# Perceiver block on one core: another opening and order of loads, context turning of all batches on TensorE, context and FFN steps in smaller pieces

**Profile.** One profiled execution on the slowest core, in us unless ns is written; L12 is line 12 of the kernel. 1 busy time (PEld: TensorE's weight loads), 2 busy tenths in 40 slices (PEclk: granted clock), 3 DMA queues, 4 the chain that ended last, 5 costly groups with the idle time before them and its releaser, 6 DMA issues.

```text
span 507.1 us, 11579 instructions
## 1 busy us (share of the span) xinstructions
PE 443.9 (88%) x4654; PEld 324.6 (64%) x4654; DVE 371.5 (73%) x850; ACT 328.9 (65%) x398; POOL 310.0 (61%) x180
## 2 busy tenths in 40 slices
PE   4777799999959999999999988999799998755754
PEld 4643267777727677677777756777577766653544
DVE  3646987779837677998768696879778887646464
ACT  2436468886727899667779965787677877532323
POOL 1103766667746977967698675776498886805100
PEclk9758899999979999999999998999999999996679
DMA  8941959999998999999999999799979999950000
GB/s 268 300 100 32 174 100 184 165 164 165 174 212 154 143 186 197 188 163 205 192 167 185 214 205 188 134 194 207 214 156 200 215 209 195 204 77 1 1 1 22
DMA packets 287133, 81.80 MB, mean 161 GB/s; under 512 B 275127, under 2 KB 284136, under 8 KB 286952
## 3 DMA queue, kind: packets, MB, share of 16 engines
q1 hardware_dynamic: 285224, 78.71, 86.8%
q10 hardware_dynamic: 1856, 2.36, 1.4%
HBM read 11.58 MB, written 0.26 MB: 23 GB/s over the span
## 4 chain that ended last, share of the span: by engine, by line
PE 37%; DMA 18%; DVE 13%; ACT 11%; POOL 8%; issue 6%; SPq 5%; ACTq 0%; POOLq 0%; DVEq 0%
PE ps L1024 36%; DMA ring<-ph 7%; DMA ring<-pl 6%; POOL pl L329 5%; ACT pw L454 4%; DVE mx L749 3%; SPq L256 3%; ACT ph L461 3%; DMA cs<-in_Wo 2%; SPq L260 2%; DMA cs<-cs 2%; POOL ln_col L337 1%; ACT cx L474 1%; DVE absorb L796 1%; DMA cs<-in_w 1%
## 5 line engine op out<-in xcount | busy, mean ns | idle before, releaser
L329 POOL TENSOR_TENSOR pl<-pw,ph 128x1024 f16<-128x1024 f32 x128 | 275.6, 2175 | 131.5 <-ACT ph L461 109.0
L1024 PE MATMUL ps<-ring,cs 128*128 128x128 f16 (+1 forms) x3200 | 191.6, 226 | 9.8 <-POOL ring L364 3.2
L749 DVE TENSOR_REDUCE mx<-ps 128x1 f32<-128x1024 f32 x128 | 154.5, 1221 | 54.0 <-PE ps L1024 51.4
L1024 PEld LDWEIGHTS ps<-ring,cs 128*128 128x128 f16 (+1 forms) x3200 | 182.6, 100 | 14.5 <-POOL ring L364 4.1
L454 ACT ACTIVATE pw<-ps,negm 128x1024 f32<-128x1024 f32 x128 | 135.4, 1110 | 86.0 <-DVE negm L752 85.9
L1024 PE MATMUL ps<-cs,qh 128*128 128x512 f16 x512 | 148.8, 392 | 12.8 <-DMA cs<-cs 6.1
L461 ACT ACTIVATE ph<-pw 128x1024 f16<-128x1024 f32 x128 | 128.1, 1054 | 8.9 <-DMA ring<-ph 8.9
L1024 PEld LDWEIGHTS ps<-cs,qh 128*128 128x128 f16 x512 | 48.5, 100 | 69.9 <-issue 17.9
L1024 PE MATMUL ps<-cs,ql 128*128 128x512 f16 x256 | 79.2, 392 | 0.0
L1024 PEld LDWEIGHTS ps<-cs,ql 128*128 128x128 f16 x256 | 25.7, 101 | 32.5 <-issue 4.0
L765 DVE COPY osb<-ps 128x128 f32<-128x128 f32 x64 | 18.3, 286 | 24.1 <-PE ps L1024 23.2
(11 more groups left out here) (187 smaller groups left out, 318.9 us busy)
## 6 DMA issues: line engine op xcount, KB each, us to landing
cs<-in_w SPq DMA_DIRECT2D x8, 512.0 KB, 4.6
cs<-in_Wkv ACTq DMA_DIRECT2D x1, 1024.0 KB, 7.6
cx<-in_ctx SPq DMA_DIRECT2D x2, 512.0 KB, 11.3
ring<-ph SPq DMA_TRANSPOSE x64, 5.1
ring<-pl SPq DMA_TRANSPOSE x64, 4.6
cs<-in_Wq ACTq DMA_DIRECT2D x1, 512.0 KB, 4.4
cs<-in_Wo ACTq DMA_DIRECT2D x1, 512.0 KB, 10.7
rowb<-in_spread SPq DMA_DIRECT2D x1, 388.0 KB, 8.2
```

The lines of the kernel that those rows point to most:

```text
L329: G.tensor_tensor(pl[:, i % 2, keys], pw[:, unit % 4, :], ph[:, i % 2, keys], ALU.subtract).then_inc(S("pl_ready"), 1)
L749: V.tensor_reduce(mx[:, i % 2, half:half + 1], REGION[unit % 3], op=ALU.max, axis=AX_X, negate=True).then_inc(S("max_read"), 1)
L1024: return T.matmul(o, a, b_, start=start, stop=stop, **k)
```

**Timings so far.**

| what | value |
|---|---|
| median of 3 runs | 509.09 us (505.37 to 509.11) |
| profiled execution, own time | 509.23 us |
| its span | 507.1 us, 11579 instructions, mean granted clock 0.928 |
| PE / PEld busy | 443.9 us (88%) / 324.6 us (64%) |
| DVE / ACT / POOL busy | 371.5 / 328.9 / 310.0 us |
| DMA packets | 287133, 81.80 MB |
| chain that ended last | PE 37%, DMA 18%, DVE 13%, ACT 11%, POOL 8%, issue 6%, SPq 5% |

**Task.**

```python
xn = _ln(x, ln1_s, ln1_b); cn = _ln(context, lnc_s, lnc_b)      # x 4x128x128, context 4x2048x128
q = xn @ Wq; k, v = jnp.split(cn @ Wkv, 2, axis=-1)             # 16 heads of 64, plus one null key/value
sim = jnp.einsum('bhid,bhjd->bhij', q * scale, k)
attn = jax.nn.softmax(jnp.where(mfull, sim, max_neg), axis=-1)
out = _ln(merge(jnp.einsum('bhij,bhjd->bhid', attn, v)) @ Wo, lno_s, lno_b)
x = x + out
x = x + _L0_attn_ref(_layernorm(x))       # 16 heads of 8, rope, squared causal scores
x = x + _L0_ffn_ref(_layernorm(x))        # x_attn, then 8 experts of 128x512 and 512x128, gelu
```

**Patch.** Opening: the loads change their order and queues (Wkv in two halves, context 0 in two halves on two queues, token order `(p t)` in place of `(t p)`, so the mask needs no turning). Wo, the value side, `c0` and `awT` move behind head 0 and head 3. The normalising of context 0 is shared by VectorE, ScalarE and GpSimd. Context 0 is turned by TensorE (`turn_first`) and context 1 in `turn_tiles`; `rotate` goes. Score units 0 to 7 use two regions of PSUM. The pieces between heads are cut smaller and stand at other heads. The FFN weights are loaded in 16 loads of 256 KB in place of 8 of 512 KB, the first four in heads 1 to 7.

```diff
+        def region(unit):
+            return REGION[unit % 2 if unit < 8 else unit % 3]
-        TURNS = (26, 27, 28, 29, 41, 42, 43, 44)
+        TURNS = (12, 13, 14, 15, 25, 27, 29, 31, 41, 43, 45, 47)
+        NORMS = {1: {6: (0, 4), 7: (4, 8), 8: (8, 9), 9: (9, 13), 10: (13, 16)}, ...}
+        CASTS = {1: (8, 11), 2: (23, 27), 3: (39, 43)}
...
         @block.sync
+            sp.dma_start(wkv[:, 0:H * DH], Wkv[:, 0:H * DH]).then_inc(S("wk_in"), 16)
...
-            def rotate(b, lo):
...
-                sp.dma_start_transpose(
-                    c_of(b, 2 + lo), c_of(b, lo).rearrange("p t d -> p (t d)")).then_inc(...)
+            LOADS = (1, 3, 5, 7, 24, 26, 28, 30, 37, 39, 41, 43, 46, 48, 50, 52)
             for i in range(NHEADS):
                 turn_hi(i)
                 turn_lo(i)
-                if i == 11:
-                    rotate(1, 0)
-                elif i == 13:
-                    rotate(1, 1)
-                elif i in (35, 37, 47, 49, 51, 53, 55, 57):
-                    load_weights((35, 37, 47, 49, 51, 53, 55, 57).index(i))
+                if i in LOADS:
+                    load_weights(LOADS.index(i))
...
         @block.gpsimd
+            gp.wait_ge(S("c_scale"), 1)
+            for t in range(13, JT):
+                last = G.tensor_scalar(cx[:, t, :], cx[:, t, :], mv[:, t, 0:1], rmask[:, t:t + 1],
+                                       op0=ALU.subtract, op1=ALU.mult)
-                if i in (2, 17, 33):
+                if i in (5, 19, 35):
                     ln_columns(i // H + 1)
...
         @block.scalar
-            act.dma_start(wkv, Wkv).then_inc(S("wkv_in"), 16)
+            act.dma_start(cx[:, 0:JT // 2, :],
+                          ctx_in[0].rearrange("(p t) d -> p t d", p=P)[:, 0:JT // 2, :]).then_inc(S("ctx_in0a"), 16)
+            act.dma_start(wkv[:, H * DH:], Wkv[:, H * DH:]).then_inc(S("wv_in"), 16)
             act.dma_start(wo, Wo.rearrange("(t p) n -> p t n", p=P)).then_inc(S("wo_in"), 16)
...
         @block.tensor
-            pe.wait_ge(S("nvb"), 1)
-            pe.wait_ge(S("wo_summed"), 1)
-            pe.wait_ge(S("aw_in"), 16)
...
-            pe.wait_ge(S("c0_ready"), 2)
             for odd in range(2):
                 ...
                 last.then_inc(S("absorb_mm"), 1)
...
+            def turn_first(part, half, bank):
+                for t in range(8):
+                    last = T.transpose(ps[:, bank, :].bitcast(F16)[:, t * P:(t + 1) * P],
+                                       c_of(0, part)[:, 8 * half + t, :], ident16[:, :])
+                last.then_inc(S("turn0_mm"), 1)
...
             def scores(i):
                 ...
-                if i % H == 0 and b < 2:
-                    pe.wait_ge(S("cTh_in"), 16 * (b + 1))
-                    pe.wait_ge(S("cTl_in"), 16 * (b + 1))
+                if i == 0:
+                    pe.wait_ge(S("turn0_act"), 1)
+                    pe.wait_ge(S("turn0_dve"), 2)
                 elif i % H == 0:
-                    pe.wait_ge(S("turned"), 4 * b - 4)
+                    pe.wait_ge(S("turned"), 4 * b)
                 for half in range(2):
                     unit = 2 * i + half
-                    if unit >= 3:
+                    if unit == 1:
+                        pe.wait_ge(S("c0_lo"), 2)
+                        pe.wait_ge(S("ql_ready"), 1)
+                        turn_first(1, 1, 2)
+                        pe.wait_ge(S("turn0_dve"), 3)
+                        pe.wait_ge(S("ql_ready"), 2)
+                    elif 2 <= unit < 8:
+                        pe.wait_ge(S("p32_ready"), unit - 1)
+                    elif unit == 8:
+                        pe.wait_ge(S("ql_ready"), 8)
+                    elif unit > 8:
                         pe.wait_ge(S("p32_ready"), unit - 2)
...
                 if i == 0:
-                    pe.wait_ge(S("ql_ready"), 2)
-                    value_output(1, PAIR6)
+                    pe.wait_ge(S("absorb_rest"), 2)
+                    query(2, 4)
+                    value_transposed()
+                    pe.wait_ge(S("nvb"), 1)
+                    pe.wait_ge(S("wo_summed"), 1)
+                    mm(ps[:, 5, 0:P], nvb[:, :], wo_sum[:, 0, :]).then_inc(S("c0_mm"), 1)
                 elif i < 3:
+                    pe.wait_ge(S("c0_ready"), 1)
+                    pe.wait_ge(S("ql_ready"), 2 * i + 1)
+                    query(2 * i + 1, 4)
+                    query(2 * i + 2, 5)
+                    value_output(i - 1, PAIR6)
...
```

More of the change, by code:

```diff
@@ L153, in build @@
         mhalf = sb("mhalf", [P, JT])
+        exp_warm = sb("exp_warm", [P, 1])
         stats_b = sb("stats_b", [P, JT, 6])
@@ L260, in turn_lo, with load_weights @@
                 sp.dma_start_transpose(pT[:, i % 3, 1], pl[:, i % 2, :]).then_inc(S(f"plT{i % 2}"), 16)
-            def load_weights(k):
+            def load_weights(n):
+                k, half = n // 2, n % 2
+                if k < 2:
+                    sp.wait_ge(S("c0_lo"), 2)
+                elif k < 4:
+                    sp.wait_ge(S("w_lo"), 2 * (k - 1))
+                else:
+                    sp.wait_ge(S("o_mm"), 2 * H)
+                dst = raw_of(k)[:, 512 * half:512 * half + 512]
                 if k < 4:
-                    sp.wait_ge(S("o_mm"), 2 * H)
+                    sp.dma_start(dst, w1[n]).then_inc(S(f"w_in{k % 4}"), 16)
                 else:
[L266 to L278, removed]
+                    sp.dma_start(dst.rearrange("p (t n) -> p t n", t=FT),
+                                 w2[n - E].rearrange("(t p) n -> p t n", p=P)).then_inc(S(f"w_in{k % 4}"), 16)
+            LOADS = (1, 3, 5, 7, 24, 26, 28, 30, 37, 39, 41, 43, 46, 48, 50, 52)
             for i in range(NHEADS):
@@ L428, in _ @@
[L428 to L432, removed]
+            root("c", sd[:, :], mv[:, :, 1], 1)
+            even, odd = (by_parity(psf[:, 2048:4096])[:, k] for k in range(2))
+            absorb4 = absorb[:, :, :].rearrange("p (j o) d -> p o j d", o=2)
+            null3 = nullm[:, :].rearrange("p (j o) -> p o j", o=2)
@@ new lines, in _, with norm_first @@
+            act.wait_ge(S("absorb_mm"), 1)
+            A.activation(absorb[:, 0, 1:P], even[:, 0, 1:P], ACT.Copy).then_inc(S("absorb0"), 1)
+            act.wait_ge(S("c_scale"), 1)
+            def norm_first(t0, t1):
+                for t in range(t0, t1):
+                    last = A.activation(cx[:, t, :], cx[:, t, :], ACT.Identity, bias=nmr[:, t:t + 1], scale=rmask[:, t:t + 1])
+                last.then_inc(S("c0_normed"), 1)
+            norm_first(8, 11)
+            act.wait_ge(S("absorb_mm"), 2)
@@ L531, in _ @@
                     null_exps(i // 4)
[L532 to L539, removed]
+                if i == 1:
+                    query_hi(4, 5, 2)
+                    value_output(0, PAIR6)
+                elif i == 2:
+                    query_hi(6, 5, 3)
+                    value_output(1, PAIR6)
+                elif i == 3:
+                    act.wait_ge(S("awT_mm"), 1)
+                    A.activation(awT[:, :], ps[:, 7, :], ACT.Copy).then_inc(S("awT_ready"), 1)
+                for b, when in NORMS.items():
+                    if i in when:
+                        norm_tiles(b, *when[i])
+                for b, when in CASTS.items():
+                    if i in when:
+                        hi_tiles(b, when.index(i))
+                if i in (14, 16, 30, 32, 46, 48, 57, 59):
+                    weight_hi((14, 16, 30, 32, 46, 48, 57, 59).index(i))
+                elif i == 55:
                     squares_of(0)
@@ L634, in _ @@
+            step(V.tensor_copy(c_of(0, 0)[:, :, 0:1], mless[:, 0:JT].unsqueeze(2)))
+            dve.wait_ge(S("ctx_in0a"), 16)
+            for t in range(JT // 2):
+                step(V.bn_stats(stats[:, t, :], cx[:, t, :]))
             settle()
+            for t in range(JT // 2):
+                step(V.bn_aggr(mv[:, t, :], stats[:, t, :]))
             dve.wait_ge(S("wkT_raw"), 1)
             V.tensor_scalar(wkT[:, :, 0:1], wkT[:, :, 0:1], -1.0, nk4[:, 0:1], op0=ALU.mult, op1=ALU.add).then_inc(S("wkT_ready"), 1)
-            dve.wait_ge(S("ctx_in0"), 32)
@@ L687, in query_both @@
                 dve.wait_ge(S("g_mm"), h + 1)
-                V.tensor_scalar(of_head(qh[:, :], h), four(ps[:, bank, :]), qbias[:, 0:1], None,
-                                op0=ALU.add).then_inc(S("qh_ready"), 1)
-                query_lo(h, bank)
-            query_lo(0, 2)
+                step(V.tensor_scalar(of_head(qh[:, :], h), four(ps[:, bank, :]), qbias[:, 0:1], None, op0=ALU.add))
+                settle()
+                V.scalar_tensor_tensor(out=of_head(ql[:, :], h), in0=four(ps[:, bank, :]), scalar=qbias[:, 0:1],
+                                       in1=of_head(qh[:, :], h), op0=ALU.add, op1=ALU.subtract).then_inc(S("ql_ready"), 1)
+            for t in range(JT // 2):
```

(144 more changed lines are left out.)

310 lines of the change are left out of this document (139 added, 171 removed).

**After the run.** The edit saved 3.7% of the run time.

| what | before | after |
|---|---|---|
| median, first comparison | 508.74 us (4 runs) | 488.51 us (488.09 to 493.11, 4 runs) |
| ratio of the times | | 0.9633, 95% interval 0.9591 to 0.9676 |
| median, later comparison, other runs | 508.60 us (7 runs) | 494.19 us (492.90 to 494.61, 4 runs), ratio 0.9698, interval 0.9628 to 0.9767 |
| profiled execution, own time / span | 509.23 / 507.1 us | 488.71 / 487.0 us |

The kernel became faster, by 3.7% and 3.0% in two comparisons.

The account below looks back on a forecast made before the run. TensorE was taken to bound the head loop at 5.49 us a head in full stretches. Terms of 5, 5.5 and 5 us summed to 15.5: 509.1 to 493.6, rounded to 493.5 us, range 482 to 504.

Parts of the forecast that it names:

- the opening: Before the head loop: first scores about 9 us earlier, some of it given back; net minus 5 us.
- The border of batches 0 and 1: Between batches 0 and 1: 5.61 us DMA-transpose wait and 2.5 us low clock go, less turning steps; net minus 5.5.
- Smaller pieces: Rest of the loop: spread steps and earlier weight loads give back half of some 10 us idle; net minus 5.
- The other side: Heads 0 to 3 stretched beyond the opening's saving, ring transposes delayed in every batch: 513 us; chance of slower 0.05.
- The tail behind the loop: Behind the head loop: it was to stay as it was.

**Why the prediction was right, and where its terms were off.**

Forecast was 493.5 us (minus 15.5); measured were 488.5 us (minus 20.2) in one comparison and 494.2 us (minus 14.4) in a second. That the second lies within 1 us of the forecast is in part luck: in its profile the opening gained 0.9 us up to head 4 where 5 were forecast, and heads 16 to 63 gained 9.3 where 5 were forecast. The main cause of the gain is that TensorE, which bounds the head loop at 5.49 us a head, no longer stands still (and then restarts at the low clock) at a few places of the loop. Between the starts of heads 11 and 63 the profiles fell from 317.8 to 301.0 us. Undoing three parts together (context 1 turned by DMA, coarse steps for batch 3 and the first output norm, late FFN weights) brought it back to 313.3 us, and the kernel from 494.2 to 502.3 us.

**The border of batches 0 and 1: right in mechanism, near in size.** The prediction said that the 5.61 us wait for the DMA transpose and 2.5 us of low clock go, for about 0.6 us in each of four turning steps, net 5.5 (its own terms give 5.7). Heads 11 to 16 took 6.5 us less; a turning head takes 5.94 us instead of 5.49, so a step costs 0.45. With the DMA transposes put back alone, a wait of 5.20 us and matmuls of 1.01 us a pair returned, and 5.9 us in those heads. The transpose was late by its place in SyncE's list: its input was ready 10.0 us before it was issued in that run; an earlier place was not tried. Of what this transpose cost, about a third was not the wait but the clock after it. By the Trainium skill ("TensorE: Matmul & The Clock Gate", "HAM oscillation — how this bites in real kernels"), work behind a long DMA wait starts cold; the trace agrees (1.01 us a pair behind the wait, 0.59 without it; granted clock 0.50, which is 1.2 GHz, in the first 3 us behind it).

**The opening: the gross gain right, what comes back explained wrongly.** The prediction had 9 us earlier scores and 4 us given back to two score regions, one more turn and the moved value work. Head 0 started 9.1 us earlier (7.0 in a second profile), and 6.6 came back by head 4, so the net was 2.6 us and not 5. Some of the 9.1 can be the clock, which the prediction did not count: from 20 to 30 us it was granted at 0.50 before and at 0.83 after (0.66 in the second profile), and no run parts the two. The step that failed is the cause of the give-back. It was one 0.6 us copy on ScalarE, that of the turned projection weights, which stood in ScalarE's list behind all the work of head 3 while it held the PSUM bank of PE's next query: PE waited 4.30 us and restarted at the low clock. With the copy moved ahead of the exponentials, heads 0 to 4 took 31.15 us instead of 37.20 (30.63 before), with the two regions and the value work as they were. The Trainium skill says in the same page ("TensorE: Matmul & The Clock Gate", "Architectural detail: the array is 16× 32×32, not 1× 128×128") that ScalarE and VectorE are strict FIFO; the trace agrees, as ScalarE ran the copy at 60.47 us, behind two exponentials and two casts, though it was idle for 4.55 us ahead of them and PE had ended the copy's input at 53.4 us.

**Smaller pieces: right in sign, sized at half.** The prediction counted some 10 us of idle PE in the rest of the loop and expected half of it, 5 us, back from spread steps and earlier weight loads. Heads 16 to 63 took 10.3 us less. The term was mis-sized because it counted gaps alone. PE's idle time in these heads fell from 11.9 to 5.7 us, about the half that was forecast; the other 4.1 us are PE's busy time (270.1 to 266.1 us), in part matmuls at the low clock behind gaps. At head 52 of the kernel before, ScalarE waited 4.94 us for a weight load, PE stood for 2.98 us, and the next six matmuls ran at 1.01 to 1.06 us a pair; the head took 9.89 us, 4.4 over the usual 5.49. But the low clock does not follow every such gap: with the three parts undone PE stood 2.63 us at the same head, the next pairs took 0.59 to 0.60 us, and the head took 9.22. With the weight steps late again heads 11 to 63 took 6.7 us more; with batch 3's steps coarse again 2.7 us more (1.8 against the second profile of the kernel after, so this one is barely clear of the scatter). The early weight steps were not free either: with them late, heads 11 to 44 took 5.4 us less, against 12.1 more in heads 44 to 63.

**The other side did not come about.** The prediction's way to 513 us had two halves. The first, heads 0 to 3 stretched by more than the opening saves, did not happen: they gave back 6.6 of 9.1 us. The second was that earlier weight loads and twelve turning steps delay the ring transposes and hold up PE. In heads 11 to 16, with four of these steps, PE was busy without a gap (29.25 of 29.25 us). In the whole loop it waited over 0.4 us for a ring transpose at three places before (0.83, 0.74 and 1.56 us) and at two after (0.79 and 1.10 us). The tail behind the loop stayed (72.98 and 72.22 us), as forecast.

**What stays open.** The whole with three parts undone is still 4.5 us faster than the kernel before between heads 11 and 63. Of this 2.7 us lie at head 43, which took 9.79 us before and 7.1 us there. The change leaves out a small memset at this place, but that explains little: with batch 3's other steps coarse again and the memset still left out, PE waited nearly as long for the subtraction ahead of it, and head 43 took 7.4 us. What differs is the clock behind the wait, as the first rows of the two profiles show (kernel before, then that run).

```profile
308.02 0.94 PE L1103 MATMUL ps<-ident,cs 128*128 128x128 f16 x8 [2.01 <-DVE cs L721]
308.75 1.06 PE L1024 MATMUL ps<-cs,qh 128*128 128x512 f16 x2
```

```profile
298.41 0.61 PE L1192 MATMUL ps<-ident,cs 128*128 128x128 f16 x8 [1.79 <-DVE cs L765]
298.86 0.59 PE L1102 MATMUL ps<-cs,qh 128*128 128x512 f16 x2
```

The granted clock in the 3 us from there was 0.52 before and 1.00 in that run. As the clock behind a gap of one length can fall in one execution and hold in another (last section), these 2 to 3 us need not belong to the change at all. The rest stays unexplained.

**What to carry to other kernels.**

In a loop bound by TensorE, list the lengths of the iterations and look at the long ones: each of those looked at here was one wait, and it cost its gap and, in some executions, slow matmuls behind it. Before crediting an edit with such a head, compare the clock behind the gap. On an engine that runs its list in order, what waits for a transfer or for a slow helper, or frees a bank that PE needs next, decides by its place in the list, not by its length: a 0.6 us copy cost 5 to 6 us. After pulling work out of an opening, check where the new first iterations get stuck, for the gain may be given back a few iterations later at a single instruction.

**What the runs showed of the hardware.**

**The clock of the opening differs between executions of the same code.** In two profiles of the unchanged kernel after, the 32 matmuls that absorb Wk into the queries start at nearly the same time behind the same wait, but take 3.47 and 5.09 us; the first row is of the first profile, the second of the later one.

```profile
14.89 3.47 PE L1099 MATMUL ps<-cs,pw 64*128 64x128 f32 x32 [1.48 <-DVE cs L680]
```

```profile
15.04 5.09 PE L1099 MATMUL ps<-cs,pw 64*128 64x128 f32 x32 [1.48 <-DVE cs L680]
```

The granted clock from 10 to 30 us tells them apart (windows of the first, then the later profile):

```profile
10.00:20.00 10.00, 8.34 (x60) 7.22 (x58) 7.45 (x48) 5.02 (x13) 1.66 (x3) 1.00 1.06 390
20.00:30.00 10.00, 7.45 (x52) 4.60 (x52) 8.32 (x13) 6.80 (x10) 3.27 (x4) 0.83 0.27 104
```

```profile
10.00:20.00 10.00, 8.52 (x50) 8.19 (x48) 7.39 (x48) 4.00 (x8) 1.52 (x2) 0.83 1.07 391
20.00:30.00 10.00, 9.13 (x49) 5.96 (x49) 6.54 (x11) 5.68 (x11) 3.95 (x5) 0.66 0.26 101
```

Head 0 starts at 31.70 and 33.86 us, and over seven profiles of six kernels with this opening between 30.41 and 34.51 us. This is 2.2 us of the 4.1 by which the two spans of the kernel after differ. The Trainium skill ("TensorE: Matmul & The Clock Gate", "What's actually happening") calls the number of cold matmuls at the start of a kernel variable between runs; these profiles agree.

**Behind a gap of 2.6 us the clock fell in one execution and held in the other.** At head 38 of the unchanged kernel after PE waits for the same exponential in both profiles, for 2.59 and 2.62 us:

```profile
268.15 1.04 PE L1099 MATMUL ps<-cs,qh 128*128 128x512 f16 x2 [2.59 <-ACT pw L474]
```

```profile
270.56 0.61 PE L1099 MATMUL ps<-cs,qh 128*128 128x512 f16 x2 [2.62 <-ACT pw L474]
```

The granted clock in the 3 us behind the gap was 0.50 in the first profile and 1.00 in the second, and the head took 9.5 and 8.3 us. In the same loop it also fell behind gaps of 2.01 and 2.98 us (kernel before) and held behind 2.88 us (the copy of the projection weights moved ahead) and 2.90 us (batch 3's steps coarse again).

**VectorE operations took longer beside GpSimd.** The four residual operations of one shape (128x128, two SBUF inputs) in the kernel before took from 345 to 2217 ns, the long ones while GpSimd ran its 2.1 us subtractions:

```profile
L796 DVE SCALAR_TENSOR_TENSOR absorb<-absorb,rs,x_sb x4: 345/965/2217, 290.9 to 454.8; 128x128 f32<-128x128 f32 x4
```

So a piece of two such operations, 0.7 us by its short form, took 3.72 us behind head 40, ahead of the next maximum on VectorE, and head 41 took 8.94 us. The Trainium skill ("SBUF — State Buffer", "SBUF: two separate sides") describes one port pair that GpSimd and such VectorE operations take in turn for a whole instruction, which fits these durations; no run here took GpSimd's work away to prove it.
